# New engine orders, clearing in quarters, token pairs per partition and two-operand factors in a four-block attention kernel

## The edit

All five orders are new lists. The key buffers are cleared in quarters of 128x1024: VectorE clears the four of buffer 0, two ahead of the moments and two between maxima and sums of block 0, GpSimd the eight of buffers 1 and 2, spread over its list. Partition `p` of an image on its way in and out holds tokens `2p` and `2p+1`, which lie side by side in memory, and no more tokens `p` and `p+128`. The small operations of group norm that took a constant or a per-partition column as a scalar of a one-operand form take it as a broadcast second operand. A `fill` step in the late part of TensorE's list puts three matmuls on zeros into the bank that the next step will write.

```diff
-HALF = IMAGES // 2
+NORM_GROUPS = ((0, 1, 2, 3), (4, 5, 6, 7))
+NORM_SIZE = {images[0]: len(images) for images in NORM_GROUPS}
+NORM_INDEX = {g: n for n, images in enumerate(NORM_GROUPS) for g in images}
+DIRECT = 4
...
 TENSOR_ORDER = """
-warm:16 xT:0@0 warm:9 xT:2@1 xT:4@2 warm:3 mean:0@3 xT:6@4 warm:3 var:0@3 fuse:0@4 warm:12 mean:4@4 qk0:0@3 v0:0@2
-qk0:1@0 scores0:0@3 qk0:2@1 var:4@0 qk0:3@4 v0:3@0 scores0:1@2 scores0:3@4 v0:1@0 qk0:4@5 scores0:2@1 scores0:4@3
...
+warm:15 xT:0@0 warm:2 xT:2@1 warm:8 mean:0@2 xT:4@3 xT:6@4 var:0@2 fuse:0@3 warm:16 mean:4@3 qk0:0@2 qk0:1@0 v0:1@4
+var:4@1 v0:0@2 qk0:3@3 scores0:0@1 scores0:1@3 scores0:3@4 v0:2@0 qk0:2@2 qk0:5@5 qk0:4@6 scores0:2@2 v0:3@6 v0:7@5
...
+probT3a:3@4 pv3:2@7 probT3b:3@6 scores3:6@71 scores3:7@63 fill:3 probT3a:4@7 y3:1 probT3a:5@4 pv3:3@7 probT3b:4@4
...
 VECTOR_ORDER = """
-clear_keys:0 moments:1 moments:0 moments:3 moments:2 own:0 mean:0 moments:4 var:0 moments:7 moments:6 shift:0
-moments:5 own:4 qk0:0 mean:4 qk0:1 prepare:0 var:4 max0:0 qk0:3 shift:4 max0:1 qk0:2 qk0:4 max0:3 max0:2 max0:4 qk0:6
...
+clear_keys:0 clear_keys:1 moments:0 moments:1 moments:2 moments:3 own:0 mean:0 var:0 moments:4 moments:7 moments:5
+shift:0 moments:6 own:4 mean:4 qk0:0 var:4 qk0:1 qk0:3 shift:4 max0:0 max0:1 qk0:2 qk0:4 qk0:5 inv0:0 inv0:1 max0:3
+max0:2 max0:5 inv0:2 qk0:6 o0:0 inv0:3 o0:1 max0:6 clear_keys:2 max0:4 qk0:7 inv0:5 clear_keys:3 max0:7 max1:1 inv0:4
...
 POOL_ORDER = """
-clear_values:0 clear_keys:2 deviation:0 gate:0 clear_keys:1 deviation:4 row:0 row:1 row:3 scale0:1 row:4 scale0:0
...
+clear_keys:8 clear_values:0 clear_keys:9 clear_keys:4 deviation:0 gate:0 deviation:4 row:0 row:1 clear_keys:5 scale0:0
+scale0:1 row:2 clear_keys:10 row:3 scale0:2 scale0:3 row:5 row:4 scale0:5 clear_keys:6 spread:1 spread:0 row:7 row:6
+scale0:4 scale0:7 scale0:6 spread:3 spread:2 pool:0 pool:1 spread:4 spread:5 clear_keys:11 pool:2 pool:3 spread:7
+spread:6 clear_keys:7 pool:5 share3a:0 pool:4 share3b:0 pool:7 pool:6 share3a:1 share3b:1 share3a:3 share3a:2
...
-    x_v = x.rearrange("b (t a) w c -> (a w) b t c", t=TILES)
-    out_v = out.rearrange("b (t a) w c -> b (a w) t c", t=TILES)
+    x_v = x.rearrange("b h (u t) c -> (h u) b t c", t=TILES)
+    out_v = out.rearrange("b h (u t) c -> b (h u) t c", t=TILES)
...
-                    sp.wait_ge(s_zero_keys[i], 1)
+                    sp.wait_ge(s_zero_keys[i], HCHUNKS)
...
-                    nc.gpsimd.memset(kdiag[g][:, :, :, :], 0.0).then_inc(s_zero_keys[g], 1)
+                    nc.gpsimd.memset(kdiag[g // HCHUNKS][:, g % HCHUNKS, :, :], 0.0).then_inc(s_zero_keys[g // HCHUNKS], 1)
...
             def own_variances(g):
-                at = slice(g, g + HALF)
-                dve.wait_ge(s_moments, g + HALF)
-                link(nc.vector.tensor_scalar(stats[:, at, :, 2], stats[:, at, :, 2], 2.0 / TOK, GN_EPS, ALU.mult, ALU.add))
+                at = slice(g, g + NORM_SIZE[g])
+                dve.wait_ge(s_moments, g + NORM_SIZE[g])
+                if g == 0:
+                    dve.wait_ge(s_eps, 1)
+                own = stats[:, at, :, 2]
+                link(nc.vector.scalar_tensor_tensor(own, own, 2.0 / TOK, epsilon[:, 0:1].unsqueeze(2).broadcast_to([128, NORM_SIZE[g], 2]), ALU.mult, ALU.add))
...
-                link(nc.vector.tensor_scalar(means[:, at], means[:, at], -1.0, part["gn_gamma"], ALU.mult, ALU.mult))
+                link(nc.vector.scalar_tensor_tensor(means[:, at], means[:, at], -1.0, part["gn_gamma"].broadcast_to([128, NORM_SIZE[g]]), ALU.mult, ALU.mult))
...
-                nc.vector.tensor_scalar(scale_gn[:, at], var_gn[:, at], part["gn_gamma"], None, ALU.mult).then_inc(s_factors, 1)
+                nc.vector.tensor_tensor(scale_gn[:, at], var_gn[:, at], part["gn_gamma"].broadcast_to(wide), ALU.mult).then_inc(s_factors, 1)
                 link(nc.vector.tensor_tensor(shift_gn[:, at], means[:, at], var_gn[:, at], ALU.mult))
-                nc.vector.tensor_scalar(shift_gn[:, at], shift_gn[:, at], part["gn_beta"], None, ALU.add).then_inc(s_factors, 1)
+                nc.vector.tensor_tensor(shift_gn[:, at], shift_gn[:, at], part["gn_beta"].broadcast_to(wide), ALU.add).then_inc(s_factors, 1)
...
             def residual3(g):
-                    mm(ps[:, C * t:C * t + C], xT[g][:, 128 * t:128 * t + 128], ident, is_transpose=True, start=t == 0, stop=False, skip_group_check=True)
+                    mm(ps[:, C * t:C * t + C], xT[g][:, t::TILES], ident, is_transpose=True, start=t == 0, stop=False, skip_group_check=True)
...
             def out3(g):
-                    last = mm(ps[:, C * t:C * t + C], oT[g][:, 128 * t:128 * t + 128], part["w3o"], start=False, stop=True, skip_group_check=True)
+                    last = mm(ps[:, C * t:C * t + C], oT[g][:, t::TILES], part["w3o"], start=False, stop=True, skip_group_check=True)
...
             def turn_images(g):
-                    last = transpose(ps[:, 128 * n:128 * n + 128], x_in[g + n // TILES][:, n % TILES, :], ident)
+                    at = TOK * (n // TILES) + n % TILES
+                    last = transpose(ps[:, at:at + TOK - TILES + 1:TILES], x_in[g + n // TILES][:, n % TILES, :], ident)
...
+            def fill(times, step, g):
+                tile, image = tiles_of_step.get(step, lambda n: [(step, n)])(g)[0]
+                ps = begin(pe, tile, image)
+                for _ in range(times):
+                    mm(ps[:, 0:TOK], warm_up[:, 0:128], warm_up[:, :], start=True, stop=True)
```

More of the change, by code:

```diff
@@ L33 @@
 TENSOR_ORDER = """
-warm:16 xT:0@0 warm:9 xT:2@1 xT:4@2 warm:3 mean:0@3 xT:6@4 warm:3 var:0@3 fuse:0@4 warm:12 mean:4@4 qk0:0@3 v0:0@2
-qk0:1@0 scores0:0@3 qk0:2@1 var:4@0 qk0:3@4 v0:3@0 scores0:1@2 scores0:3@4 v0:1@0 qk0:4@5 scores0:2@1 scores0:4@3
-v0:4@0 qk0:6@5 qk0:5@6 v0:5@2 scores0:6@5 qk0:7@2 scores0:5@0 probT0:1@2 v0:2@4 probT0:0@3 o0:1@2 o0:0@3 scores0:7@2
-probT0:4@3 qk1:0@1 v1:0@4 v1:1@6 scores1:0@1 scores1:1@7 o0:4@3 probT0:2@0 v0:7@1 probT0:3@7 v0:6@4 o0:2@0 o1:0@4
-probT0:5@7 o1:1@0 o0:3@4 o0:5@0 qk2:0@4 qk1:2@5 qk1:4@3 scores2:0@42 scores1:2@5 scores1:3@3 scores1:5@0 v2:1@1
@@ new lines @@
+var:4@1 v0:0@2 qk0:3@3 scores0:0@1 scores0:1@3 scores0:3@4 v0:2@0 qk0:2@2 qk0:5@5 qk0:4@6 scores0:2@2 v0:3@6 v0:7@5
+scores0:5@3 probT0:0@0 v0:6@1 probT0:1@7 scores0:4@0 qk0:6@7 o0:0@6 v0:5@2 o0:1@7 scores0:6@2 qk1:0@7 v0:4@1 v1:0@4
+qk0:7@6 probT0:3@1 probT0:2@3 scores0:7@7 scores1:1@1 scores1:0@6 v1:1@0 o0:2@3 o0:3@0 probT0:5@5 o1:1@4 o1:0@0 v1:3@5
+qk1:2@4 qk2:0@0 o0:5@7 probT0:4@0 scores2:0@36 o0:4@0 v2:1@4 probT0:7@5 scores1:3@0 scores1:2@7 qk1:4@3 probT2:0@4
+o0:7@5 v1:2@3 probT2:1@4 v2:0@0 scores1:5@7 scores1:4@5 o2:0@0 o1:3@3 o1:2@4 o2:1@0 qk2:2@4 v1:4@3 probT0:6@0
@@ new lines @@
+scores2:2@45 v1:5@0 kv3:0@3 o0:6@7 o1:4@0 o1:5@4 v2:2@7 qk1:6@5 qk2:4@4 probT2:2@0 q3:0@6 v2:3@4 scores2:4@73
+probT2:3@4 o2:2@5 o2:3@4 q3:1@7 scores1:7@5 scores1:6@3 scores3:0@46 scores3:1@75 v1:6@3 kv3:2@0 v2:5@4 v1:7@3
+probT2:5@2 q3:3@1 o1:6@7 o1:7@2 o2:5@4 probT2:4@2 qk2:6@1 v2:4@4 v2:7@7 scores2:6@16 o2:4@7 q3:2@0 x3:0@5 scores3:3@74
+scores3:2@06 kv3:4@1 probT2:7@7 probT3b:0@2 v2:6@3 probT2:6@7 o2:7@0 q3:4@7 o2:6@3 probT3a:0@0 q3:7@7 q3:6@3 pv3:0@0
+q3:5@3 y3:0 kv3:6@0 scores3:5@37 scores3:4@46 x3:4@0 probT3a:1@2 probT3b:1@3 probT3a:2@2 probT3b:2@7 pv3:1@3 x3:1@2
@@ L48 @@
+probT3a:3@4 pv3:2@7 probT3b:3@6 scores3:6@71 scores3:7@63 fill:3 probT3a:4@7 y3:1 probT3a:5@4 pv3:3@7 probT3b:4@4
+probT3b:5@3 x3:2@6 x3:3@7 x3:5@1 y3:2 y3:3 pv3:4@3 pv3:5@4 probT3a:7@3 y3:4 x3:6@7 probT3b:7@2 y3:5 probT3a:6@0
+probT3b:6@2 x3:7@1 pv3:7@3 pv3:6@2 y3:7 y3:6
 """
 SCALAR_ORDER = """
-xT:4 xT:6 fuse:0 norm:0 norm:2 norm:1 v0:0 norm:3 v0:3 norm:4 norm:7 exp0:0 v0:1 norm:6 norm:5 exp0:1 exp0:3 v0:5 v0:4
-exp0:4 probT0:1 v0:2 probT0:0 exp0:2 qk1:0 probT0:4 exp0:5 exp1:0 exp1:1 v1:0 probT0:2 v0:6 probT0:3 v1:1 probT0:5
@@ L52 @@
[L52 to L56, removed]
@@ L57 @@
-probT3b:5 pv3:2 exp3a:6 exp3b:6 probT3a:4 probT3b:4 probT3a:5 exp3a:7 exp3b:7 pv3:4 pv3:5 probT3b:6 probT3a:6
-probT3a:7 probT3b:7 pv3:6 pv3:7
+xT:4 xT:6 fuse:0 norm:0 norm:1 norm:2 norm:3 v0:0 v0:1 norm:5 norm:4 exp0:0 norm:6 norm:7 exp0:1 v0:2 probT0:0 v0:3
+probT0:1 exp0:2 exp0:3 v0:6 v0:5 exp0:5 v0:4 qk1:0 probT0:3 exp0:4 probT0:2 exp1:1 v1:1 exp1:0 v1:0 v0:7 probT0:5
+exp0:7 qk2:0 exp0:6 probT0:4 qk1:2 v1:3 exp2:0 exp2:1 v2:1 probT0:7 qk1:4 probT2:0 exp1:3 exp1:2 v2:0 exp1:5 v1:2
+probT2:1 exp1:4 qk2:2 v1:4 probT0:6 v1:5 exp2:2 kv3:0 exp2:3 qk2:4 v2:2 probT2:2 v2:3 qk1:6 probT2:3 exp2:4 exp2:5
@@ L59 @@
+q3:0 exp1:7 q3:1 exp1:6 v1:6 kv3:2 exp3a:0 v1:7 probT2:5 v2:5 exp3a:1 exp3b:0 q3:3 qk2:6 probT2:4 v2:4 v2:7 exp2:7
+q3:2 exp2:6 kv3:4 exp3a:3 probT2:7 probT3b:0 probT2:6 exp3a:2 v2:6 exp3b:1 exp3b:2 q3:4 probT3a:0 q3:6 q3:7 pv3:0
+exp3b:3 q3:5 kv3:6 probT3a:1 exp3a:5 probT3b:1 exp3b:5 probT3a:2 exp3a:4 pv3:1 probT3b:2 exp3b:4 pv3:2 probT3b:3
+probT3a:3 exp3a:6 probT3a:4 probT3a:5 exp3a:7 exp3b:7 pv3:3 probT3b:4 exp3b:6 probT3b:5 pv3:4 pv3:5 probT3a:7
```

(93 more changed lines are left out.)

## What the kernel has to compute

```python
# block 0: group norm (16 groups), then full attention over 256 tokens
h = group_norm(x, gamma, beta);  q, k, v = h@wq+bq, h@wk+bk, h@wv+bv
x = h + softmax(q @ k.T * C**-0.5) @ v
# block 1: attention inside each row of 16 tokens, 16 wide queries and keys
q, k, v = relu(x@Wq+bq), relu(x@Wk+bk), x@Wv+bv
x = gamma * softmax(q @ k.T) @ v + x
# block 2: full attention over 256 tokens, 16 wide queries and keys
x = gamma * softmax((x@Wb) @ (x@Wc).T) @ (x@Wd) + x
# block 3: keys and values from a 3x3 stride 2 average pool (64 tokens).
# Queries, keys and values are reshaped to 64 batches as they lie in memory,
# so each batch has 32 query rows and 8 key rows for every one of 8 channel parts
q = (x@w_q+b_q).reshape(64, 256, 16)
k = (pool(x)@w_k+b_k).reshape(64, 64, 16);  v = (pool(x)@w_v+b_v).reshape(64, 64, 16)
x = (softmax(q @ k.T / 4) @ v).reshape(x.shape) @ w_o + b_o + x
```

## The kernel as it stood

| | |
|---|---|
| median of 2 runs | 127.15 us (127.09 to 127.2) |
| profiled execution, its time | 124.32 us |
| profiled execution, its span | 122.3 us |
| busy: TensorE matmul / weight load | 108.6 us (89%) / 85.6 us (70%) |
| busy: VectorE / ScalarE / GpSimd | 85.9 us (70%) / 75.1 us (61%) / 63.3 us (52%) |
| chain that ended last, shares | PE 57%, DVE 15%, POOL 11%, issue 8%, ACT 7% |
| mean granted TensorE clock | 0.986 |

### Its profile

The page is one execution under the profiler, slowest core; times in us unless marked ns, Lnnn a source line. Parts: engine busy times, 40 slices in busy tenths (PEclk is TensorE's granted clock), DMA queues, the critical chain, the costliest instruction groups (busy, mean ns, idle before and its releaser), DMA issues.

```text
span 122.3 us, 3865 instructions
## 1 busy us (share of the span) xinstructions
PE 108.6 (89%) x1523; PEld 85.6 (70%) x1523; DVE 85.9 (70%) x196; ACT 75.1 (61%) x220; POOL 63.3 (52%) x111
## 2 busy tenths in 40 slices
PE   6899569999999989999999989997978965997991
PEld 4677459888689559977866668666755664597980
DVE  4868978843147644748746998999699993798702
ACT  0433605968496997654889656783656793486360
POOL 8907915478718323528400880569689709205700
PEclk9999999999999995999999999999999999999999
DMA  3990000000000000000025212521330141540273
GB/s 38 315 320 1 0 0 5 3 0 3 0 0 5 3 0 5 0 0 0 5 72 142 31 18 64 150 30 22 84 109 25 32 126 44 70 43 10 65 195 89
DMA packets 15522, 6.49 MB, mean 53 GB/s; under 512 B 9361, under 2 KB 14865, under 8 KB 15505
## 3 DMA queue, kind: packets, MB, share of 16 engines
q1 hardware_dynamic: 13872, 4.93, 17.8%
q10 hardware_dynamic: 1632, 1.33, 4.2%
HBM read 4.68 MB, written 1.57 MB: 51 GB/s over the span
## 4 chain that ended last, share of the span: by engine, by line
PE 57%; DVE 15%; POOL 11%; issue 8%; ACT 7%; POOLq 0%; DVEq 0%
PE bank L817 9%; PE bank L762 9%; PE bank L781 6%; PE bank L801 5%; PE bank L868 5%; PE bank L854 5%; PE bank L885 3%; DVE stats L555 3%; POOL kdiag L404 3%; PE bank L814 3%; DVE prob L658 2%; ACT qT L463 2%; PE bank L746 2%; DVE negmax L656 2%; DVE inv L665 2%
## 5 line engine op out<-in xcount | busy, mean ns | idle before, releaser
L472 ACT ACTIVATE prob<-bank,negmax 128x256 f32<-128x256 f32 (+1 forms) x48 | 19.2, 412 | 4.6 <-DVE negmax L610 2.7
L373 POOL TENSOR_TENSOR prob<-prob,inv 128x512 f32<-128x512 f32 x16 | 16.2, 1044 | 10.5 <-DVE inv L668 10.5
L817 PE MATMUL bank<-probT,v 128*128 128x256 f32 x64 | 16.5, 389 | 0.3 <-ACT v L453 0.2
L762 PE MATMUL bank<-packed,xT 128*128 128x128 f32 (+1 forms) x96 | 15.8, 299 | 0.1
L762 PEld LDWEIGHTS bank<-packed,xT 128*128 128x128 f32 x96 | 13.8, 206 | 2.7 <-issue 2.4
L817 PEld LDWEIGHTS bank<-probT,v 128*128 128x128 f32 x64 | 11.0, 190 | 2.9 <-ACT v L453 0.9
L656 DVE TENSOR_REDUCE negmax<-bank 128x8 f32<-128x512 f32 x16 | 10.9, 679 | 2.5 <-PE bank L844 2.5
L453 ACT ACTIVATE v<-bank 128x256 f32<-128x256 f32 (+1 forms) x24 | 8.8, 387 | 5.8 <-PE bank L762 5.7
L498 ACT ACTIVATE probT<-bank 128x512 f32<-128x512 f32 x16 | 9.1, 595 | 5.3 <-PE bank L854 5.3
L479 ACT ACTIVATE probT<-bank 128x512 f32<-128x512 f32 x16 | 9.6, 599 | 4.2 <-PE bank L801 4.0
L639 DVE SCALAR_TENSOR_TENSOR xT<-bank,packed,xT 128x256 f32<-128x256 f32 x16 | 7.6, 482 | 6.2 <-PE bank L817 3.7
(11 more groups left out here) (100 smaller groups left out, 228.9 us busy)
## 6 DMA issues: line engine op xcount, KB each, us to landing
kdiag<-k_rows SPq DMA_DIRECT2D x32, 64.0 KB, 2.3
out_dram<-x_all SPq DMA_DIRECT2D x8, 128.0 KB, 1.9
x_all<-in_x_dram SPq DMA_DIRECT2D x2, 256.0 KB, 4.8
x_all<-in_x_dram ACTq DMA_DIRECT2D x2, 256.0 KB, 5.7
vdiag<-v_rows SPq DMA_DIRECT2D x8, 64.0 KB, 3.1
packed<-in_pack_dram ACTq DMA_DIRECT2D x1, 384.5 KB, 6.3
k_rows<-kT SPq DMA_DIRECT2D x4, 64.0 KB, 1.5
v_rows<-vt SPq DMA_DIRECT2D x4, 64.0 KB, 2.0
```

What stands on the lines that cost most here:

```text
L373: nc.gpsimd.tensor_tensor(p, p, inv[g][:, h, :].unsqueeze(2).broadcast_to([128, HEADS, KEYS]), ALU.mult)\
L472: last = nc.scalar.activation(prob[g][:, t, 0:keys], psum(f"scores{layer}", g)[:, keys * t:keys * t + keys], ACT.Exp, bias=negmax[g][:, t, ...
L762: last = mm(ps[:, wide * t:wide * t + wide], xT[g][:, 128 * t:128 * t + 128], weights, start=True, stop=True)
L817: last = mm(ps[:, 0:TOK], vals[:, k, 0:C], probT[g][:, 0, TOK * k:TOK * k + TOK], start=k == 0, stop=k == TILES - 1)
```

## A guess before measuring

TensorE was taken to bound the middle, so an earlier start carries through. Gains of 2.9 (stall), 0.7 (late part) and 0.2 us (token pairs) sum to 3.8: 127.15 - 3.8 = 123.4 us, range 120.4 to 126.2 us in 8 of 10.

## Measured

New time over old: 0.951, so faster.

The changed kernel takes 118.4 us (median of 11 runs, 117.9 to 119.08). The kernel before, run beside it, takes 126.46 us (median of 10 runs, 123.81 to 127.57), so the medians are 8.1 us apart. The ratio is 0.951, with a 95% interval of 0.946 to 0.956; it compares undisturbed runs alone, which for the kernel before are those of 123.8 to 125.4 us, while the median counts all. The forecast of 123.4 us was too slow, and its range of 120.4 to 126.2 us did not hold the time.

A forecast was written before the change was run, and what follows sets the result against it.

The forecast's parts named there:

- TensorE bounds the middle, so what comes earlier carries to the end: From 25 to 60 us TensorE is almost always busy, so starting that dense stretch earlier should shorten the whole kernel.
- The stall of 3.62 us, taken at 2.9 us: Second norm half at the start: small VectorE operation held beside a GpSimd memset; removing it gains 2.32 to 3.4 us.
- the second guard of the forecast: At the start: memsets cut into quarters, so none beside the small VectorE operation is longer than 0.88 us.
- The late part, taken at 0.7 us: From 100 us on TensorE is idle for 5.7 us; new order and fill should recover 0.7 us.
- 0.2 us from token pairs: At the end: token pairs shorten the last store of 1.9 us by perhaps 0.2 us.
- The clock, put at 1.8 us at most: From 40 to 60 us: granted clock 0.91 costs at most 1.8 us; left as it is, a chance either way.
- The rival, a list that blocks and a second slow stretch (128 us): Dense stretch: an engine blocks on late data, a second 1.8 us slow-clock stretch joins; 128 us, no chance of its own given.

## Looking back

### Why the prediction was wrong: the clock was left out of the sum

Two causes make up most of the measured 8.1 us, and the forecast held one of them. The main cause between the medians is TensorE's clock, about 3.7 us: the old kernel's median was 126.46 us, while its one run at a mean granted clock of 0.997 of full speed took 122.8 us. The kernel after ran at 0.996 to 1.000 and took 118.4 us, so 4.4 us remain at like clock, and most of them, about 3.3 us, are the stall of VectorE at the start. How the two share the gain depends on the runs compared. Of 32 runs of the old kernel 13 had a clock of 0.959 (median 127.2 us), 7 of 0.972 (125.1 us), and 11 of 0.983 to 0.986 (124.1 us). Against the last, 5.7 us separate the kernels, of which about 1.3 us are clock, and there the stall is the larger part.

**TensorE bounds the middle, so what comes earlier carries to the end: right.** TensorE is busy 19.99 of the 20 us from 40 to 60 us in the kernel after, and holds 81% of the chain. With the stall alone taken out of the old kernel the first scores came 2.25 us earlier, and the time fell by about as much at like clock.

**The stall of 3.62 us, taken at 2.9 us: right.** With that one operation changed in the old kernel, it took 0.17 us with the memset of 3.51 us still beside it. That kernel took 121.1 to 121.8 us at a clock of 0.983 to 0.984, against a median of 124.1 us for the old kernel at like clock: about 2 us or more. With matmuls on zeros among the narrow ones of the middle, which kept the clock up, runs with and without the stall at a clock of 0.991 or above differ by 124.2 - 120.9 = 3.3 us (medians of one set of runs). Those with the stall also had 18 matmuls on zeros in the wait ahead of the first scores; these alone left the old kernel at 123.78 us, as it is at that clock. The quarters, the second guard of the forecast, were not needed for it.

**The late part, taken at 0.7 us, and 0.2 us from token pairs: the first at the low end, the second not seen.** All of the change but the lists, in its one run at nearly full clock (0.997), took 119.1 us, so the new lists are worth about 0.7 us beyond the clock. Against the old kernel with the changed form and nine added matmuls on zeros (120.19 us) it is 1.8 us, and those matmuls themselves took some of that. Between the two traces TensorE's idle time from 60 us on fell by 2.55 us. The longest pause in the value steps of block 3, where nothing is shown that it waits for, took 0.73 us instead of 2.25 us; but with the old lists, the changed form and the nine matmuls, spreading those steps took the pause away and the time did not fall (120.94 us against 120.19 us). The stores take 1.9 us in both kernels, and the loads of the images on SyncE's queue 4.5 us instead of 4.8 us; pairs, quarters and the remaining forms together showed no gain (122.75 us against 121.81 us with the one form). What the fill step is worth was not tried.

**The clock, put at 1.8 us at most and left out of the sum "a chance either way": the step that failed.** It failed twice. First, the sum was taken from the timed 127.15 us, but the losses were read from a profiled execution of 124.32 us, with one stretch of half clock of 3.4 us and a mean clock of 0.986. Runs of about 127 us have a mean clock of 0.959 and so, by that measure, about three such stretches; no trace of such a run was kept. Second, the stretch is no chance of the run. 31 of 32 runs of the old kernel had a mean clock of 0.986 or below, and in the profiles with the old lists it comes at the end of a block of some 4.4 us in which TensorE runs only narrow matmuls (32 columns, 16 rows, 16x32), with a wait of 0.51 us among them. Nine full-width matmuls on zeros in that block, on top of the changed form, raised the clock from 0.972-0.984 to 0.996-1.000, and lowered the time from 121.8 to 120.2 us, though they are work added. The new lists put the same narrow steps between full ones, and their clock is full as well. All of the change but the lists ran at 0.986 or below in three of four runs and took 122.75 us, so the lists are worth 4.35 us by the medians, not 0.7 us. How much of that 4.35 us is the clock itself is not split: its runs at 0.986 and the one at 0.997 are 3.6 us apart, and 0.011 of 120 us of mean clock is only 1.3 us.

The Trainium skill, "TensorE: Matmul & The Clock Gate", section "What's actually happening", names two levels of the clock, 1.2 and 2.4 GHz. The rows here agree: the granted clock in the stretch is 0.50, and 1.00 around it.

Open are the further losses of clock, behind the middle. With the middle kept busy by the nine matmuls but the stall left in, one trace shows half clock near 101 us, after a pause of 1.93 us in the value steps of block 3. The pause is not the cause by itself: the trace of the unchanged kernel has one of 2.25 us there and a clock of 1.00 behind it, and with those steps spread half of the runs still lost clock. With the stall taken out the clock stayed at 0.996 or above in 8 of 8 runs, against 0.991 or above in 6 of 14 with the stall left in. But those 14 also had 18 matmuls on zeros ahead of the first scores, so the stall is a likely cause and not a shown one, and why it should act some 80 us later was not found.

**The rival, a list that blocks and a second slow stretch (128 us): it went the other way.** The further slow stretches were in the old kernel's runs, by their mean clock, and the new lists have none.

### What to carry to other kernels

Compare the profiled execution's time with the timed median before adding up a forecast: here 124.3 against 127.15 us meant, by the mean clock of such runs, that about two of three slow-clock stretches were not in the page. A drop in the granted clock inside a TensorE-bound kernel is a cost that the order of the work can take away: look at what TensorE ran just ahead of it, and put narrow matmuls between full ones. A small VectorE operation that takes twenty times its usual time beside a GpSimd memset is worth one changed form before anything is moved.

### What the runs showed of the hardware that was not expected

TensorE's clock fell from 43 us on, in the old kernel with the one changed form, although its rows report TensorE busy for 0.99 to 1.00 us of each of the three microseconds up to 42 us, and for 0.49 us of the next one. The busy share gave little warning; what ran there were narrow matmuls. With nine full-width ones among them the clock stayed at 1.00 in the same place.

Not every VectorE operation is held by a GpSimd memset. In the old kernel a one-operand form (`tensor_scalar`) on SBUF data of 128x8 was held for 3.62 us. With that one form changed, a `tensor_tensor` with both inputs in SBUF took 0.17 us in the middle of the memset, and two `tensor_scalar` of 128x1 on SBUF data took 0.20 and 0.14 us, so the one-operand form is not held at every size. The Trainium skill, "SBUF — State Buffer", section "Who interferes with whom", says that `tensor_scalar` can enter a mode in which whoever issues first holds the shared ports for the whole instruction, and that an operation with two SBUF inputs contends with a GpSimd instruction that reads SBUF, not with one that only writes it. Both agree with these times: 3.62 us, and 0.17 us beside a memset of 3.51 us. Who issued first the rows don't settle: the held operation's row starts at 12.09 us and the memset's at 12.15 us in the trace of the old kernel.

A pause in a run of small matmuls that waits for nothing shown (1.71 to 2.25 us here) need not be worth its length: with those matmuls spread out, 0.91 and 1.01 us of waiting for other engines stood in its place, and the time did not fall.
